# Three kinds of second-layer loads issued by GpSimd instead of the sync engine

## What was changed

In the second layer the three loads `xl`, `rl` and `rx` move from the sync engine's program into GpSimd's, at the same places in the list of steps and with the same waits ahead of them. The first two get semaphores of their own for the second layer, so the counts that GpSimd and VectorE wait for change with them. The first layer stays as it was, and so do sizes, buffers and all other transfers.

```diff
+        s_xin1 = [sem(f"xin_in_second{i}") for i in range(2)]
+        s_rl1 = [sem(f"rs_in_second{i}") for i in range(4)]
...
-                elif k == "xl":
+                elif k == "xl" and TILES[i].l == 0:
...
-                    if X.l == 1:
-                        for w in (W2OF[i - NT0 + 1, 0], W2OF[i - NT0 + 1, 1], W2OF[i - NT0, 1]):
-                            sy.wait_ge(s_rst[w % 4], 16 * (w // 4 + 1))
...
-                elif k == "rl":
+                elif k == "rl" and W2N[i][0] < NG:
...
-                elif k == "rx":
...
         def gpsimd_program(gp):
...
+                elif k == "xl" and TILES[i].l == 1:
+                    X = TILES[i]
+                    gp.wait_ge(s_ms[i % 2], 32 * (i // 2))
+                    gp.wait_ge(s_lap, i - 1)
+                    for w in (W2OF[i - NT0 + 1, 0], W2OF[i - NT0 + 1, 1], W2OF[i - NT0, 1]):
+                        gp.wait_ge(s_rst[w % 4], 16 * (w // 4 + 1))
+                    src, r0 = x1_d, own(X.q0)
+                    gp.dma_start(out=xin[i % 2][:, 0:512], in_=src[r0:r0 + 128, 0:512]).then_inc(s_xin1[i % 2], 16)
+                    gp.dma_start(out=xin[i % 2][:, 512:1024], in_=src[r0 - 1:r0 + 127, 512:1024]
+                                 ).then_inc(s_xin1[i % 2], 16)
+                elif k == "rl" and W2N[i][0] >= NG:
+                    f, at, hf = W2N[i]
+                    X = TILES[at]
+                    gp.wait_ge(s_ms[at % 2], 32 * (at // 2 + 1))
+                    if hf == 1:
+                        if at in (NT0 - 1, NT - 1):
+                            gp.wait_ge(s_tail, 16 * (X.l + 1))
+                        else:
+                            gp.wait_ge(s_ms[(at + 1) % 2], 32 * ((at + 1) // 2 + 1))
+                    if i >= 4:
+                        gp.wait_ge(s_rst[i % 4], 16 * (i // 4))
+                        if W2N[i - 4][0] < NG:
+                            gp.wait_ge(s_xc, i - 3)
+                    r0 = own(X.q0)
+                    gp.dma_start(out=rs[i % 4][0:X.m, :],
+                                 in_=mid_d[X.l][r0:r0 + X.m, 512 * hf:512 * hf + 512]).then_inc(s_rl1[i % 4], 16)
+                elif k == "rx":
+                    f, at, hf = W2N[i]
+                    X = TILES[at]
+                    r0 = own(X.q0)
+                    gp.wait_ge(s_rad, i - 1)
+                    if i in (W2N0[NG], W2N0[2 * NG - 1]):
+                        gp.wait_ge(s_tail, 16 if f == NG else 32)
+                    gp.dma_start(out=x2l[i % 2][0:X.m, :],
+                                 in_=xf_d[r0:r0 + X.m, 512 * hf:512 * hf + 512]).then_inc(s_x2l[i % 2], 16)
                 elif k == "ra":
...
-                    gp.wait_ge(s_rl[i % 4], 16 * (i // 4 + 1))
+                    if f < NG:
+                        gp.wait_ge(s_rl[i % 4], 16 * (i // 4 + 1))
+                    else:
+                        gp.wait_ge(s_rl1[i % 4], 16 * (i // 4 + 1 - (W2N0[NG] - i % 4 + 3) // 4))
```

More of the change, by code:

```diff
@@ L928, in sync_program @@
                         sy.wait_ge(s_lap, i - 1)
-                    if X.l == 1:
-                        for w in (W2OF[i - NT0 + 1, 0], W2OF[i - NT0 + 1, 1], W2OF[i - NT0, 1]):
-                            sy.wait_ge(s_rst[w % 4], 16 * (w // 4 + 1))
-                    src, r0 = xf_d if X.l == 0 else x1_d, own(X.q0)
+                    src, r0 = xf_d, own(X.q0)
                     sy.dma_start(out=xin[i % 2][0:X.m, 0:512], in_=src[r0:r0 + X.m, 0:512]).then_inc(s_xin[i % 2], 16)
@@ L1757, in vector_program @@
                     v.wait_ge(full_a[W.a % 2], W.a // 2 + 1)
-                    v.wait_ge(s_xin[i % 2], xin_no(i))
+                    if X.l == 0:
+                        v.wait_ge(s_xin[i % 2], xin_no(i))
+                    else:
+                        v.wait_ge(s_xin1[i % 2], 32 * len(range(NT0 + (NT0 + i) % 2, i + 1, 2)))
                     v.tensor_tensor(out=xin[i % 2][0:X.m, :], in0=pw[0:X.m, :], in1=xin[i % 2][0:X.m, :],
```

## What the kernel has to compute

```python
def _layer(x, wqkv, qs, ksc, wo, lg, lb, w1, b1, w2, b2):
    h = shift_token(x)                      # second half of the features, one token back
    q, k, v = jnp.split(h @ wqkv, 3, axis=-1)
    ...                                     # l2norm, rotary
    o = local_attention(q, k, v)            # window 512, look one window back, 8 heads
    x = x + o @ wo
    h = layernorm(shift_token(x)) * lg + lb
    a, g = jnp.split(h @ w1 + b1, 2, axis=-1)
    return x + (a * gelu(g)) @ w2 + b2

x = x + _L0_attn_ref(_layernorm(x), ...)    # the front part
y = _layernorm(x)
for l in range(2):
    y = _layer(y, ...)
x = x + y
```

## Where the time went without the edit

| | |
|---|---|
| median of 3 runs | 2217.37 us (2212.14 to 2336.15) |
| the profiled execution | 2214.61 us, span of its slowest core 2213.1 us |
| TensorE busy | 1955.1 us, 88% of the span |
| VectorE, ScalarE, GpSimd busy | 56%, 38%, 19% |
| a stretch of second product and attention in the second layer, 1771 to 1838 us | TensorE 60.49 us busy of 67, GpSimd 19.82, DMA share 0.80, 183 GB/s |
| the stretch of first product after it, 1838 to 1904 us | TensorE 65.82 us busy of 66, GpSimd 6.53, DMA share 0.54, 176 GB/s |
| chain that ended last | TensorE 68%, DMA 13%, VectorE 7%, sync engine 3% |

### Profiler output for the unedited kernel

The page is one execution under the profiler, slowest core; times in us unless marked ns, Lnnn a source line. Parts: engine busy times, 40 slices in busy tenths (PEclk is TensorE's granted clock), DMA queues, the critical chain, the costliest instruction groups (busy, mean ns, idle before and its releaser), DMA issues.

```text
span 2213.1 us, 41810 instructions; the slowest of 8 cores (2194.8 to 2213.1 us)
## 1 busy us (share of the span) xinstructions
PE 1955.1 (88%) x13112; PEld 1058.1 (48%) x13112; DVE 1240.7 (56%) x2261; ACT 849.8 (38%) x1775; POOL 422.2 (19%) x454
## 2 busy tenths in 40 slices
PE   3479995668998989999999997898999989999897
PEld 2134442244554555555555554454554545545453
DVE  6648883764554565465555652555555565555621
ACT  3224553254254253452543533424334243342420
POOL 0035751000021020120201201113022130221303
PEclk8579997878999999999999999999999999999989
DMA  9777996574685794745737758869385693856852
GB/s 237 191 174 152 168 157 131 115 130 137 186 132 138 208 156 139 193 128 184 171 104 203 166 159 182 242 209 197 112 223 146 202 210 120 222 149 206 171 176 91
DMA packets 206499, 371.56 MB, mean 168 GB/s; under 512 B 103929, under 2 KB 124025, under 8 KB 204176
## 3 DMA queue, kind: packets, MB, share of 16 engines
q1 hardware_dynamic: 184592, 259.76, 42.7%
q0 software_dynamic: 21696, 109.13, 25.6%
HBM read 341.50 MB, written 86.57 MB: 193 GB/s over the span
## 4 chain that ended last, share of the span: by engine, by line
PE 68%; DMA 13%; DVE 7%; issue 4%; SPq 3%; ACT 2%; DVEq 2%; POOL 0%; ACTq 0%; POOLq 0%
PE pg L1351 31%; PE pg L1364 8%; PE pa L1225 5%; DMA pr<-pr 4%; PE pa L1183 4%; DMA xin<-xf_sp 3%; PE pg L1204 3%; PE pa L1260 3%; DMA wqkvb<-xs 3%; PE pa L1319 2%; SPq L878 2%; PE pa L1271 2%; DMA x_sp<-rs 2%; DVE small L1714 1%; PE pt L1283 1%
## 5 line engine op out<-in xcount | busy, mean ns | idle before, releaser
L1351 PE MATMUL pg<-hT,w1r 128*128 128x384 bf16 (+1 forms) x4224 | 706.4, 326 | 1.3 <-DMA w1r<-w1b_sp 0.9
L1351 PEld LDWEIGHTS pg<-hT,w1r 128*128 128x128 bf16 x4224 | 408.6, 98 | 282.7 <-issue 19.2
L1364 PE MATMUL pg<-w2s,ms 128*128 128x512 bf16 (+1 forms) x1628 | 439.6, 382 | 8.8 <-DVE ms L1803 8.8
L1803 DVE SCALAR_TENSOR_TENSOR ms<-pg,small,gl 128x384 bf16<-128x384 f32 (+1 forms) x264 | 163.2, 618 | 361.9 <-PE pg L1351 361.9
L1475 ACT ACTIVATE pr<-pa,small 128x640 bf16<-128x640 f32 (+5 forms) x296 | 223.0, 753 | 316.1 <-DVE small L1714 278.8
L1505 ACT ACTIVATE gl<-pg,small 128x384 bf16<-128x384 f32 (+1 forms) x264 | 153.3, 581 | 489.6 <-PE pg L1351 489.5
L1714 DVE TENSOR_REDUCE small<-pa 128x1 f32<-128x640 f32 (+5 forms) x296 | 227.3, 769 | 142.3 <-PE pa L1274 140.9
L1074 POOL TENSOR_TENSOR rs<-rs,b2b 128x512 f32<-128x512 f32 (+1 forms) x74 | 93.9, 1271 | 555.4 <-DMA rs<-mid_sp 554.5
L1364 PEld LDWEIGHTS pg<-w2s,ms 128*128 128x128 bf16 (+1 forms) x1628 | 130.3, 98 | 83.1 <-issue 15.2
L1225 PE MATMUL pa<-xTb,wqkvb 128*128 128x384 bf16 (+1 forms) x800 | 144.5, 325 | 0.5
L1271 PE MATMUL pa<-kring,qz 128*128 128x128 bf16 (+4 forms) x640 | 127.1, 287 | 13.7 <-ACT pr L1475 11.1
(11 more groups left out here) (171 smaller groups left out, 2447.5 us busy)
## 6 DMA issues: line engine op xcount, KB each, us to landing
w1r<-w1b_sp SPq DMA_DIRECT2D x264, 512.0 KB, 4.4
w1b_sp<-w POOLq DMA_DIRECT2D x14, 1536.0 KB, 16.7
mid_sp<-xin POOLq DMA_DIRECT2D x72, 256.0 KB, 4.4
rs<-mid_sp SPq DMA_DIRECT2D x72, 256.0 KB, 5.2
wqkvb<-xs SPq DMA_DIRECT2D x32, 512.0 KB, 9.9
x2r<-xs SPq DMA_DIRECT2D x22, 512.0 KB, 16.8
xf_sp<-x2r POOLq DMA_DIRECT2D x18, 512.0 KB, 14.8
xTb<-xT_sp SPq DMA_DIRECT2D x24, 384.0 KB, 6.7
```

The costliest lines, as they stand in the source:

```text
L1351: mm = t.matmul(pg[:, 512 * q:512 * q + w], w1r[n % RW1][:, 1024 * q + 128 * c:1024 * q + 128 * c + 128], hT[:, 388 * c + c0:388 * c + c0 ...
L1364: mm = t.matmul(pg[0:X.m, 512 * hf:512 * hf + 512], ms[:, 388 * j + q0:388 * j + q0 + X.m], w2s[:, DIM * j + 512 * hf:DIM * j + 512 * hf + ...
L1803: v.scalar_tensor_tensor(out=ms[:, c0:c0 + w], in0=pg[:, 512:512 + w], scalar=b1[l][:, NJ + i:NJ + i + 1], in1=gl[n % 2][:, 0:w], op0=OP.a ...
```

## Forecast, written ahead of the run

The prediction took TensorE to bound the second layer's interleaved stretches, idling partly on transposes queued in the sync engine. Sum: 2217 - 16 + 4 = 2205 us, with 2182 to 2226 us in 8 of 10 cases.

## Timing with the edit

The kernel needs nearly the same time, 0.35% less.

The kernel takes 2207.88 us after the change (median of 20 executions), against 2213.91 us for the kernel before in the same rounds; the ratio is 0.9965, with a 95% interval of 0.9953 to 0.9978. That is 0.35% or 7.7 us less, between 4.9 and 10.4 us. Some executions in which one die ran at a lower granted clock are left out of the ratio. The profiled execution took 2205.59 us; the mean span of its eight cores is 2193.7 us, and 2202.8 us before.

The account below looks back on a forecast made before the run.

Parts of the forecast that it names:

- What bounds the stretches: Second layer's interleaved stretches: TensorE bounds them, 60.5 us busy of 67; the in-order sync engine causes waits for transposed probabilities.
- The reason for it: Sync engine's queue, one stretch: transposes 29 us, loads about 6, gaps; no slack of roughly 50 where a load awaits GpSimd's add.
- The load that it named, at 1791.87 us: Sync engine's queue in one stretch: a load that also had to wait for GpSimd's add, leaving no slack.
- Half of the 32.9 us back, about 16 us: TensorE's second-layer wait for transposed probabilities, 32.9 us: taking the loads out of the sync queue returns half, about 16 us.
- the transpose's own latency after a stretch's last tile: End of each stretch: this latency is not shortened by the change and stays in TensorE's wait; no separate size given.
- The charge of 4 us for GpSimd in the last group and for smaller delays: Last group, without attention: GpSimd lacks room and front loads have half their lead; with smaller delays, 4 us lost.
- The strong way to slower: GpSimd stands at landings before result stores, banks free late: 2 us a unit over 30 units, 2261 us; slower by over 2%: 0.06.

## Looking back

### Why the prediction was right in direction and too large in its main term

- **What bounds the stretches: right.** The prediction said that the sync engine, which issues transposes and loads in order, has no time to spare in the six stretches where the second product of a group runs beside the attention of the next. It had hardly any: in the last five of them it stood waiting for a transpose's input for 0.8 us a stretch before, and for 7.1 us after. With the loads moved, a transpose starts 0.62 us after its exponential instead of 1.80, and TensorE's wait for transposes fell from 31.1 to 24.3 us, as the mean of eight cores. By the traces this is the main cause of the measured gain of 0.35%. With 8-byte loads put back into the sync engine's queue at the same places, and no waits, the start went to 1.22 us; with the waits put back and no loads it was 0.77 us. So half of the delay is shown to be issue time and an eighth the waits; 0.4 us came back with neither.
- **The reason for it: wrong in part.** The prediction's own figures, 29 us of transposes, 6 of loads and 3.6 of gaps in 50, leave 11 us, and it took these as used up where a load waits for GpSimd's add. The load that it named, at 1791.87 us, follows the end of the transposes ahead of it by 0.11 us, and such waits held the sync engine for 0.7 us in the whole second layer on core 0. The lack of time has another reason: a stretch takes 44.6 us from its first transpose to its last, and a transpose takes the sync engine 1.34 us on average, not 1.21.
- **"Half of the 32.9 us back, about 16 us": mis-sized.** 6.8 us came back, about a fifth. The prediction saw that the bytes stay on the DMA engines, but laid the rest of the wait to the transpose's own latency after a stretch's last tile. The runs show otherwise: with the moved loads cut to one row the wait was 9.5 us, 8.9 of it in the first of the six stretches, and in the others the last heads did not wait at all. In the changed kernel a transpose starts 1.2 us sooner but takes 4.51 us to land instead of 4.09. It stayed at 4.54 us when the 8-byte loads made it start later again, so the longer landing goes with the loads on GpSimd and not with the earlier start; what lengthens it there is not shown. With the moved loads cut to one row it lands in 3.58 us. And with the loads cut to one row but left on the sync engine, the wait was 9.8 us though transposes still started 1.65 us late: the lead of five heads covers the delay nearly, as long as landings are quick. The traffic was the larger cost, and the change does not touch it.
- **The page that bears on it.** The Trainium skill, page "DMA: Bandwidth & Descriptors", section "Issuing engines are not separate DMA queues", says that DMAs from the scalar, sync or gpsimd engine end on the same 16 DMA engines and that several issuers save only the sequencer's time. The traces agree: on core 0 the two queues keep the DMA engines busy for 68.0% of the time against 67.6% before, and what was gained is that a transpose starts 1.2 us sooner.
- **The charge of 4 us for GpSimd in the last group and for smaller delays: its first part is not there.** GpSimd does fall behind in that group and waits up to 1.74 us for front rows, but the last first-product matmul and the last add of a result are as far apart as before, 29.9 to 30.0 us. The smaller delays are: TensorE's waits for anything but transposes rose from 27.65 to 30.17 us, 0.98 us of that through VectorE's product (last section), while the end of the program became 1.2 us shorter. The sum is -6.8 + 2.5 - 1.2 = -5.5 us. The eight spans fell by 9.1 us on average, 3.2 of that ahead of the first transpose, where nothing was changed.
- **The strong way to slower did not happen.** GpSimd standing at a landing before each store was priced at 2 us a unit, 60 us in all; all waits of TensorE but those for transposes grew by 2.5 us.
- **The sum came near with some luck.** The forecast was 12 us less, too large by about half; 7.7 us were measured. Its gain was more than twice too large, and its charge was too large as well, so the two errors partly cancel; the median of 2217 us from which it started also lies 3.5 us above the one measured beside the changed kernel.

What stays open: with the 8-byte loads put back into the sync engine's queue the wait was 26.9 us instead of 24.3, with a scatter of some 10 us between cores, and the times of the two kernels cannot be told apart. With the front rows' loads alone moved the wait fell by only 2.3 us, and the time cannot be told from that of the whole change either. That the start of the transposes follows the issue time is shown; how much of the gain in time follows from it is read from the waits in the traces, and no time confirms it to better than a few microseconds.

### What to carry to other kernels

Moving loads to another engine's queue took away their issue time and their place in line, and nothing of their load on the shared DMA engines (68.0% busy against 67.6%). Before such a move, split the latency that the consumer sees into the delay before the issue and the time from issue to landing: here they were 1.8 and 4.1 us, and cutting the second to 3.4 us made the first nearly harmless. A direct way to tell is a run that leaves every issue and wait in place and cuts the bytes.

### What the runs showed that was not expected

**GpSimd's adds and VectorE's small steps slow each other.** GpSimd issues the loads of a group's residual rows at once (1436.74 us on core 0); on the sync engine they stood behind 13 loads of weights, which wait for TensorE, until 1468.78 us. So GpSimd's adds of the first second-layer group moved from 1473.7 us to 1441.0 us on core 0, into VectorE's reciprocal roots. VectorE's timeline on core 0, before:

```profile
1455.33 0.55 DVE L1682 TENSOR_TENSOR pr<-pr 48x384 f32<-48x384 f32 x1
1455.95 0.55 DVE L1684 SCALAR_TENSOR_TENSOR pr<-pr 48x384 f32<-48x384 f32 x1
```

and after, then GpSimd's timeline at that time:

```profile
1448.75 1.47 DVE L1710 TENSOR_TENSOR pr<-pr 48x384 f32<-48x384 f32 x1
1450.30 1.46 DVE L1712 SCALAR_TENSOR_TENSOR pr<-pr 48x384 f32<-48x384 f32 x1
```

```profile
1448.12 1.69 POOL L1112 TENSOR_TENSOR rs<-rs,x2l 128x512 f32<-128x512 f32 x1 [0.15 <-POOL x2l L1109]
1449.77 1.58 POOL L1102 TENSOR_TENSOR rs<-rs,b2b 128x512 f32<-128x512 f32 x1
```

Steps of 0.55 us took 1.47 us, and GpSimd's adds 1.6 to 1.7 us instead of 1.26. In the changed kernel the steps of this form that met none of GpSimd's adds took 0.55 us each (324 on the eight cores, 0.552 at most), and 19 of the 36 that met one took 1.46 us or more. VectorE's busy time from the first transpose on rose from 437 to 445 us, and in that first group TensorE waited 0.98 us, both as means of eight cores, for VectorE's product where it had not before. With the front rows alone moved, VectorE stayed at 437 us. The Trainium skill, page "SBUF — State Buffer", section "Who interferes with whom", says that a VectorE instruction with two SBUF inputs contends with a GpSimd instruction that reads SBUF; the rows agree.

**The program's end depends on what GpSimd had issued.** GpSimd's last store on core 0, before:

```profile
2202.90 0.54 POOL L1092 DMA_DIRECT2D out<-rs  x1 [4.16 <-DVE rs L1811]
```

From its start to the end of the span (2213.1 us) pass 10.2 us; after the change, from 2194.56 to 2203.4 us, 8.8. The store lands in 2.3 us in both. The rest is a closing step of GpSimd that took 7.42 us before, 6.11 us after, 8.80 us with the front rows alone moved, and 4.72 us in the changed kernel with the moved loads cut to one row. It stayed at 6.11 us where the changed kernel got 8-byte loads or waits back on the sync engine, or smaller loads for the keys and values there, and at 7.42 us where the kernel before had the sync engine's loads cut: it moved only where GpSimd's own transfers did. It does not follow their number in one direction; what in them sets it was not tried.
